# Node weights and degree roots prepared inside the gathering stage, expert weights loaded from the tail's sync program, the offsets table given a semaphore of its own

### What is the reference?

```python
# graph layer, 6250 nodes x 256, 206250 edges (the kernel's sizes)
es, ev = ys[dst], yv[dst]                       # gathered rows
ns = segment_sum(mid_s, src); nv = segment_sum(mid_v, src)
dn = rsqrt(maximum(deg, 1.0))                   # deg: edges of each node
ns, nv = ns * dn[:, None], nv * dn[:, None, None]
os_ = ns @ w2_s * inv2 + sc_s                   # inv2 = 1 / sqrt(128)
ov = einsum('nud,uv->nvd', nv, w2_v) * inv2 + sc_v
...                                             # each divided by its rms, times g
x = x + gnn + mixer
# experts
xf = layernorm(x)
logits = mean(xf, rows) @ Wr + br               # softmax, capacity, softmax
top_w, top_i = top_k(routing, 2)
h = gelu(einsum('nd,edf->enf', xf, W1) + b1)
y = einsum('enf,efd->end', h, W2) + b2
x = x + layernorm(sum(top_w * y[top_i]) + xf)
```

### What was edited?

- In the gathering stage `w2` gets a tile of its own. SyncE loads it at the first `finish` hook and copies its parts around at the `middle` hook; VectorE scales it at the first `join` hooks. The root and the reciprocal of the degrees are done at the `middle` hooks.
- The first table, `offs`, gets its own semaphore, and SyncE starts its loads on that alone; the other engines wait for the other tables as before. The tile `x_t` moves to `region_c`, and `junk` shares the place of `lane`.
- The tail's sync program loads the last norm's vectors, waits for the chosen experts' numbers, and loads their weights into tiles at the place where `phase_experts` expects them. The tail's other semaphore counts follow.

```diff
@@ phase_gather
+    w2 = e.w2 = ar.take(4, P)
-    mix_t, x_t, bres = ar.take(D), ar.take(D), ar.take(D)
-    junk = ar.take(D // 2).bitcast(BF16)
+    mix_t, x_t, bres = ar.take(D), big.take(D), ar.take(D)
+    junk = lane.bitcast(BF16)
...
-            for n, table in enumerate((offs, here, ahead, behind, to)):
-                sp.dma_start(table[0:1], e.plan_d[n:n + 1]).then_inc(pl_ld, 16)
+            sp.dma_start(offs[0:1], e.plan_d[0:1]).then_inc(offs_ld, 16)
+            for n, table in enumerate((here, ahead, behind, to)):
+                sp.dma_start(table[0:1], e.plan_d[n + 1:n + 2]).then_inc(pl_ld, 16)
             sp.dma_start(lows, e.plan_d[5:6].broadcast_to([P, TW * P])).then_inc(pl_ld, 16)
             sp.dma_start(bres, io["b_res"].broadcast_to([P, D])).then_inc(pl_ld, 16)
-            sp.wait_ge(pl_ld, PLAN * 16 + 16)
+            sp.wait_ge(offs_ld, 16)
...
             def finish(u, g):
+                if g == 0 and isinstance(u, int) and u == 0:
+                    sp.dma_start(w2, io["w_node2"]).then_inc(w2_ld, 16)
...
             def middle(_, g):
+                if g == 0:
+                    sp.wait_ge(w2_ld, 16 + 16)
+                    sp.dma_start(w2[64:128, 0, 64:128], io["w_node2"][64:128, 2, 64:128]).then_inc(w2_ld, 16)
+                    sp.dma_start(w2[0:64, 3, 64:128], io["w_node2"][0:64, 1, 0:64]).then_inc(w2_ld, 16)
+                    sp.dma_start(w2[:, 1], io["w_node2"][:, 2]).then_inc(w2_ld, 16)
+                    sp.dma_start(w2[:, 2], io["w_node2"][:, 1]).then_inc(w2_ld, 16)
...
             def middle(_, g):                      # VectorE
                 if g == 1:
...
+                    link(dve.reciprocal(dn, dn))
...
             def join(u, g):                        # VectorE
+                if g == 0 and isinstance(u, int) and u == 0:
+                    dve.wait_ge(w2_ld, 16 + 16 * 5)
+                    dve.tensor_scalar(w2, w2, float(128 ** -0.5 / 8), None, ALU.mult).then_inc(w2_rdy, 1)
+                if g == 1 and isinstance(u, int) and u == 0:
+                    dve.wait_ge(w2_rdy, 1)
+                    dve.tensor_scalar(w2[64:128, 3], w2[64:128, 3], INV_SQRT3, None, ALU.mult).then_inc(w2_rdy, 1)
...
             def middle(_, g):                      # ScalarE
                 if g == 0:
                     act.wait_ge(ft_sq, NT)
+                    act.activation(dn, e.deg[:], ACT.Sqrt).then_inc(gam_a, 1)
@@ phase_tail
+    f1, f2, fb1, fb2, lng, lnb = expert_weights(ar)
+    w2, dn = e.w2, e.dn
...
-            sp.dma_start(w2, io["w_node2"]).then_inc(w_ld, 16)
...
-            sp.wait_ge(w_ld, 16 + 16)
-            (the four copies of w2's parts)
...
+            sp.dma_start(lng, io["ln_g"].broadcast_to([P, D])).then_inc(f_ld, 16)
+            sp.dma_start(lnb, io["ln_b"].broadcast_to([P, D])).then_inc(f_ld, 16)
+            sp.wait_ge(v, B0 + 34)
+            chosen = [sp.value_load(e.pick[0:1, n:n + 1], min_val=0, max_val=NE - 1) for n in range(2)]
+            for n, ex in enumerate(chosen):
+                sp.dma_start(f1[:, n], io["ffn1"][bass.ds(ex, 1)]...).then_inc(f1_ld, 16)
+            for n, ex in enumerate(chosen):
+                sp.dma_start(f2[:, n], io["ffn2"][bass.ds(ex, 1)]...).then_inc(f_ld, 16)
+                sp.dma_start(fb1[:, n], io["ffb1"][bass.ds(ex, 1)]...).then_inc(f_ld, 16)
+                sp.dma_start(fb2[:, n], io["ffb2"][bass.ds(ex, 1), :]...).then_inc(f_ld, 16)
...
-            dve.wait_ge(a, 1)                      # VectorE
-            link(dve.reciprocal(dn, dn))
-            dve.wait_ge(w_ld, 16 + 16 * 5)
-            scale = float(128 ** -0.5 / 8)
-            dve.tensor_scalar(w2, w2, scale, None, ALU.mult).then_inc(w_rdy, 1)
-            dve.wait_ge(w_rdy, 1)
-            dve.tensor_scalar(w2[64:128, 3], w2[64:128, 3], INV_SQRT3, None, ALU.mult).then_inc(w_rdy, 1)
...
-            act.activation(dn, e.deg[:], ACT.Sqrt, bias=0.0).then_inc(a, 1)
@@ phase_experts
-            chosen = [sp.value_load(...)]          # and the ten loads, now in the tail
```

More of the change, by code:

```diff
@@ L172, in setup @@
     e.C = e.sb("region_c", [P, 2 * NP])
-    e.arena = Arena(e.sb("scratch", [P, 14300]), 14300)
+    e.arena = Arena(e.sb("scratch", [P, 14304]), 14304)
     e.ident = e.sb("ident", [P, P])
@@ L1199, in phase_gather @@
     y = [big.take(TP, D) for _ in range(TP)]
+    w2 = e.w2 = ar.take(4, P)
     ident = e.ident
     S = e.sem
+    offs_ld, w2_ld = S("offsets_ld"), e.part_ld[0]
+    w2_rdy = e.w2_rdy = S("w2_ready")
     pl_ld, ln_i, consts = S("plan_ld"), S("lane_iota"), S("zeros_and_lane")
@@ L1209, in phase_gather @@
     io = e.io
-    mix_t, x_t, bres = ar.take(D), ar.take(D), ar.take(D)
-    junk = ar.take(D // 2).bitcast(BF16)
-    nf2, o2, gam, dl, th = (e.stat[:, k] for k in (3, 9, 10, 6, 7))
+    mix_t, x_t, bres = ar.take(D), big.take(D), ar.take(D)
+    junk = lane.bitcast(BF16)
+    nf2, o2, gam, dl, th, dn = (e.stat[:, k] for k in (3, 9, 10, 6, 7, 0))
+    e.dn = dn
     ft_ld, ft, ft_sq, ft_st, gam_v, gam_a = (S(n) for n in (
@@ L1285, in _ @@
             dve.wait_ge(consts, 2)
-            dve.wait_ge(pl_ld, PLAN * 16 + 16)
+            dve.wait_ge(pl_ld, PLAN * 16)
             def sources(h):
@@ L1367, in middle @@
                 if g == 1:
-                    dve.wait_ge(gam_a, 2)
+                    dve.wait_ge(gam_a, 3)
                     link(dve.tensor_scalar(nf2, nf2, MIN_NORM, None, ALU.max))
                     link(dve.reciprocal(dl, nf2))
+                    link(dve.reciprocal(dn, dn))
                 if g == 3:
-                    dve.wait_ge(gam_a, 3)
+                    dve.wait_ge(gam_a, 4)
                     link(dve.tensor_scalar(th, th, MAXN, None, ALU.min))
@@ L1376, in join @@
             def join(u, g):
+                if g == 0 and isinstance(u, int) and u == 0:
[4 more added lines that the diff above has]
+                    dve.tensor_scalar(w2[64:128, 3], w2[64:128, 3], INV_SQRT3, None, ALU.mult).then_inc(w2_rdy, 1)
                 if g == 2:
-                    dve.wait_ge(gam_v, 7)
+                    dve.wait_ge(gam_v, 8)
                     dve.wait_ge(ft_ld, 32 * u + (16 * NT + 32))
@@ L1392, in _ @@
         def _(act):
-            act.wait_ge(pl_ld, PLAN * 16 + 16)
+            act.wait_ge(pl_ld, PLAN * 16)
             def dot(it, k):
@@ L1450, in _ @@
                 clear(e.banks[k]).then_inc(cleared, 1)
-            pe.wait_ge(pl_ld, PLAN * 16 + 16)
+            pe.wait_ge(pl_ld, PLAN * 16)
             def window(it, k):
@@ L1471, in _, with expert_weights @@
             ring_steps(pe, nothing, nothing, nothing, (window, 0))
+def expert_weights(ar):
+    return ar.take(2, 2, FF), ar.take(2, 4, D), ar.take(2, 4), ar.take(2, D), ar.take(D), ar.take(D)
 def phase_tail(nc, e):
@@ L1478, in phase_tail @@
     ar.reset()
-    w2 = ar.take(4, P)
+    f1, f2, fb1, fb2, lng, lnb = expert_weights(ar)
+    w2, dn = e.w2, e.dn
     own = ar.take(G7, D)
     aggT = ar.take(2, 512)
-    dn = ar.take(NT)
     junk = ar.take(D).bitcast(BF16).rearrange("p (k d) -> p k d", k=2)
@@ L1499, in phase_tail @@
     xc = e.C[:, :].rearrange("p (c n) -> p c n", c=2)
-    w_rdy, v, a, p, c_rdy = (S(n) for n in ("w2_ready", "route_vec", "route_act", "route_pe", "route_const"))
+    w_rdy = e.w2_rdy
+    f_ld, f1_ld = e.part_ld[2:4]
+    v, a, p, c_rdy = (S(n) for n in ("route_vec", "route_act", "route_pe", "route_const"))
     own_ld, OWN0 = e.stored, 32 * (NT // G7)
     x_ld, X0, NX = e.conv_st, 16 * (N // 512 + 1), NCH
-    w_ld, r_ld = e.part_ld[0:2]
+    br_ld, r_ld = e.part_ld[0:2]
     t_done, aT, prod, g_rdy, sq, roots, norms = (S(n) for n in (
@@ L1509, in phase_tail @@
     b_t, b_r, b_x, b_sum = (e.banks[n:n + 2] for n in (0, 2, 4, 6))
-    B0 = 1
+    B0 = 0
     with nc.Block() as block:
@@ L1526, in _ @@
                 load_own(i)
-            sp.wait_ge(w_ld, 16 + 16)
[L1528 to L1533, removed]
+            sp.dma_start(wr, io["wr"].rearrange("(k p) n -> p k n", p=P)).then_inc(br_ld, 16)
+            sp.dma_start(br[0:1], io["br"]).then_inc(br_ld, 16)
             for i in range(NT):
@@ L1539, in _ @@
                     load_own(i + G7)
+            sp.dma_start(lng, io["ln_g"].broadcast_to([P, D])).then_inc(f_ld, 16)
[3 more added lines that the diff above has]
+            for n, ex in enumerate(chosen):
+                sp.dma_start(f1[:, n], io["ffn1"][bass.ds(ex, 1)].rearrange("o (k p) f -> p (o k) f", p=P)
+                             ).then_inc(f1_ld, 16)
+            for n, ex in enumerate(chosen):
+                sp.dma_start(f2[:, n], io["ffn2"][bass.ds(ex, 1)].rearrange("o (f p) d -> p (o f) d", p=P)
+                             ).then_inc(f_ld, 16)
+                sp.dma_start(fb1[:, n], io["ffb1"][bass.ds(ex, 1)].rearrange("o p f -> p (o f)")).then_inc(f_ld, 16)
+                sp.dma_start(fb2[:, n], io["ffb2"][bass.ds(ex, 1), :].broadcast_to([P, D])).then_inc(f_ld, 16)
             for k in range(G7):
@@ L1615, in _ @@
```

(16 more changed lines are left out.)

### Where does the old version spend its time?

How to read it: one execution, slowest core, us unless ns; L and a number is a source line. 1 busy time by engine, 2 the same in 40 slices (tenths; PEclk the granted TensorE clock), 3 DMA queues, 4 the chain that set the end, 5 groups by cost and what they waited for, 6 DMA issues and landing times. The chain is left out here.

```text
span 4841.4 us, 107094 instructions
## 1 busy us (share of the span) xinstructions
PE 4165.7 (86%) x16332; PEld 2294.3 (47%) x16333; DVE 3775.9 (78%) x9505; ACT 3255.1 (67%) x10357; POOL 3329.7 (69%) x3494
## 2 busy tenths in 40 slices
PE   4888989878888888858888888888888888888998
PEld 3676555566666666623333332233323233336566
DVE  8766666688888888858888888888888888878123
ACT  5455333368888888637887877777777777768222
POOL 4777777777777777767777777777777777752500
PEclk9999999999999999979999999999999999999999
DMA  4444444444444444347777777777777777753000
GB/s 135 134 156 157 151 149 149 148 139 138 137 136 135 137 138 137 127 139 218 221 222 218 223 220 219 220 220 228 227 226 226 225 224 224 223 168 99 31 17 27
DMA packets 525166, 807.21 MB, mean 167 GB/s; under 512 B 168839, under 2 KB 297991, under 8 KB 525068
## 3 DMA queue, kind: packets, MB, share of 16 engines
q0 software_dynamic: 159744, 441.38, 28.9%
q1 hardware_dynamic: 365324, 364.73, 25.7%
HBM read 530.89 MB, written 274.87 MB: 166 GB/s over the span
## 5 line engine op out<-in xcount | busy, mean ns | idle before, releaser
L1275 POOL DMA_INDIRECT region_c<-y_d,scratch x1712 | 1665.7, 973 | 541.2 <-issue 407.8
L536 POOL DMA_INDIRECT sorted_d<-scratch x1616 | 1562.3, 967 | 550.6 <-issue 496.2
L1465 PE MATMUL ring<-region_c,scratch 128*128 128x512 f32 x3424 | 1707.3, 621 | 269.3 <-DVE region_c L1357 267.3
L1042 PE MATMUL ring<-scratch 128*128 128x256 f32 x3232 | 884.1, 400 | 184.8 <-DVE scratch L627 100.2
L1465 PEld LDWEIGHTS ring<-region_c,scratch 128*128 128x128 f32 x3424 | 584.1, 190 | 901.4 <-issue 901.4
L1402 ACT ACTIVATE bank<-region_c,scratch 128x64 f32<-128x64 f32 x3424 | 958.8, 303 | 26.6 <-DMA region_c<-y_d,scratch 25.1
L1411 ACT ACTIVATE acc<-ring x857 | 508.3, 593 | 455.7 <-ACT acc L1411 219.1
L1042 PEld LDWEIGHTS ring<-scratch 128*128 128x128 f32 x3232 | 580.1, 193 | 438.0 <-DVE scratch L627 151.8
L1402 ACT ACTIVATE scratch<-region_c,scratch 128x64 f32<-128x64 f32 x1712 | 574.1, 335 | 0.0
L1320 DVE TENSOR_TENSOR region_c<-region_c,scratch 128x384 f32<-128x384 f32 x856 | 471.8, 551 | 0.0
L1334 DVE TENSOR_TENSOR region_c<-bank,scratch 128x384 f32<-128x384 f32 x856 | 470.5, 550 | 0.0
(11 more groups left out here) (307 smaller groups left out, 6362.9 us busy)
## 6 DMA issues: line engine op xcount, KB each, us to landing
scratch<-sorted_d SPq DMA_DIRECT2D x856, 262.0 KB
region_c<-y_d,scratch POOLq DMA_INDIRECT x1712
sorted_d<-scratch POOLq DMA_INDIRECT x1616
region_c<-conv_d SPq DMA_DIRECT2D x49, 384.0 KB
conv_d<-acc SPq DMA_DIRECT2D x72, 256.0 KB
scratch<-mix_d SPq DMA_DIRECT2D x98, 128.0 KB
mix_d<-scratch SPq DMA_DIRECT2D x98, 128.0 KB
scratch<-in_a_dram SPq DMA_DIRECT2D x101, 64.0 KB
```

What stands on the lines that cost most here:

```text
L536: pool.indirect_dma_start(e.sorted_d, bass.IndirectOffsetOnAxis(ap=idx[:, slot:slot + 1], axis=0), rows[:, slot], None).then_inc(put[slot] ...
L1042: mm = pe.matmul(bank_w[s][:, k * D:(k + 1) * D], h2T[h][:, q * P:(q + 1) * P], w3z[:, k], start=True, stop=True)
L1275: pool.indirect_dma_start(y[k][:, t], None, e.y_d, bass.IndirectOffsetOnAxis(ap=pay[k][:, t, DST:DST + 1].bitcast(U32), axis=0)).then_inc( ...
L1465: mm = pe.matmul(e.ring[:, bass.ds(now, 512)], hot[k][:, t], msg[k][:, t], start=False, stop=(t % 2 == 1), skip_group_check=True)
```

### How long did it take before?

| what | us |
|---|---|
| median of three runs | 4848.25 (4845.57 to 4848.5) |
| the profiled execution's own time | 4843.25 |
| its span | 4841.4 |
| TensorE busy | 4165.7 (86%) |
| VectorE busy | 3775.9 (78%) |
| GpSimd busy | 3329.7 (69%) |
| ScalarE busy | 3255.1 (67%) |
| all DMA, mean | 167 GB/s |

### What was predicted before the run?

The prediction took loads that stall every engine at three seams as the cost, with GpSimd setting the gathering's pace. It summed 9 + 3 + 2.4 - 1 = 13.4 us saved, so 4835 us, range 4828 to 4841 us.

### Faster or slower?

Run time stayed within half a per cent, down by 0.28%.

The changed kernel takes 4833.61 us, median of nine runs (4827.51 to 4837.58). The kernel before, in nine runs that include the three shown above, takes 4846.52 us (4845.57 to 4853.21). The ratio is 0.9972 with a 95% interval of 0.9962 to 0.9982: faster by 0.28%, about 13 us. The profiled execution of the changed kernel has a span of 4831.7 us against 4841.4, 9.7 us less.

What follows compares the result with a forecast made beforehand.

Steps and rivals of the forecast that it cites:

- The tail: At the tail's start, TensorE's 11.04 us idle before its first product with w2 goes; 9 us won after part comes back.
- the part that comes back: In the tail, time returned: the square root's table load of 1.28 us between first tiles, and 0.7 us for late mixer rows.
- The start of the gathering: SyncE's first edge load, 4.9 us after the last table load, waits for the offsets alone: 3 us won.
- The start of the experts: Of 3.9 us from ready numbers to first weight load, about 1.5 us of reading stays: 2.4 us won.
- The charge of 1 us: In the gathering, about 1.1 us of added VectorE work and four more SyncE issues, mostly vanishing behind GpSimd: 1 us lost.
- The way to end slower: Gathering loop loses 1% of its pace through moved tiles or late edge loads: 22 us more, about 4857 us.
- the three seams: Starts of tail, gathering and experts, where every engine stands still for a load: 9, 3 and 2.4 us won.

### Why was the prediction right, and where its reasons were not?

The main cause of the measured gain is that TensorE no longer waits for w2 at the start of the tail. Before, its first product with w2 came 12.1 us after the stage's start, after 11.04 us of idle time; in the changed kernel it comes after 1.5 us, and the stage up to the experts' numbers shrank from 135.8 to 127.2 us. With this part alone, the preparation of w2 and of the degree roots inside the gathering stage, the kernel took 4822.58 us against 4832.21 us for the kernel before beside it. That is a ratio of 0.9982 (0.9973 to 0.9991), out of 0.9972 (0.9962 to 0.9982) for the whole change.

The trace of the kernel before shows what the wait was made of. The last copy of w2's parts was issued at 4349.15, 8.1 us into the tail, behind four broadcasts of gains and five loads of rows, and VectorE could scale w2 at 4352.50. TensorE's first product with w2 followed at 4353.23, and VectorE's first addition of mixer rows at 4360.48:

```profile
4349.15 0.43 SPq L1531 DMA_DIRECT2D scratch<-in_w_node_dram  x1
...
4352.50 0.43 DVE L1564 TENSOR_SCALAR scratch<-scratch 128x512 f32<-128x512 f32 x1 [9.37 <-DMA scratch<-in_w_node_dram]
...
4360.48 0.60 DVE L1580 SCALAR_TENSOR_TENSOR acc<-acc,scratch 128x64 f32<-128x64 f32 x2
```

The idle time also cost something afterwards. TensorE's granted clock (the third number from the end in a row of windows) was 0.50 from 4344 to 4356, the lower of its two levels (1.2 of 2.4 GHz). The first product took 2.08 us there, against 1.13 us in the changed kernel, where the grant was 1.00.

```profile
4353.00:4354.00 1.00, 0.77 (x3) 0.77 (x4) 0.18 (x1) 0.00 (x0) 0.00 (x0) 0.50 0.00 0
```

Point by point:

- **The tail, predicted 9 us, measured 8.6 us.** The size held, the reason for the part that comes back only in part. The prediction put 1.3 us on the square root's table load and 0.7 us on late mixer rows. The trace of the changed kernel shows VectorE idle for 4.60 us at the third tile for rows of sc_d (the term added to the product with w2), which the prediction did not have, and then 1.1 us for the mixer's first rows. The last of these waits to end is the mixer's: the addition of its first rows began 11.2 us after the tail's start, 8.2 us earlier than before (19.4 us), though the first product with w2 came 10.6 us earlier. So the mixer's rows were late, as predicted, and later than predicted. Both delays come from what stands ahead in the queue: the broadcasts of the gains g_s and g_v go out before these rows. The kernel before sent them in the same place, where their slow passage fell within the wait for w2. With the broadcasts left out both waits were gone, the mixer's addition began after 7.9 us, and the tail took 125.0 us, 2.2 us less than in the changed kernel; part of this can be the four issues that are saved. What the table load costs is not settled: without the broadcasts VectorE stood 1.62 us for the first root, which had to wait for the table, and with them that time lies within the longer waits.
- **The start of the gathering, predicted 3 us.** The first gather comes 3.4 us earlier. The first pair of profiles seemed to lose it again, since the gathers took 2196.7 instead of 2193.7 us from first to last. A difference of 3 us is what executions differ by: two kernels with the same gathering loop, profiled on one chip, took 2184.8 and 2188.3 us. The eight profiles range from 2184.8 to 2196.7 us, but part of that range may be the chips', since the kernel before takes 4846.52 us where the first pair ran and 4832.21 and 4835.19 us where the others did. Putting the wait for all tables back made the changed kernel slower by 4.0 us in the medians (4826.52 against 4822.56 us, and only one run of the faster kernel reached into the times of the slower) and the stage longer by 2.8 us, with gathers of 2189.8 and 2189.9 us.
- **The start of the experts, predicted 2.4 us, measured 2.1 us** (from 9.2 to 7.1 us between the end of the numbers' conversion and TensorE's first product) in the first pair; in the second profile of the changed kernel it was 6.6 us. The issue of the first weight load moved by the full 2.4 us; the weights then took 5.6 instead of 5.2 us to the product. In time, the expert loads moved alone gave a ratio of 0.9994 (0.9985 to 1.0003), which by itself is not clear of no change.
- **The charge of 1 us for the work added to the gathering was neither seen nor excluded.** On one chip the gathers took 2184.8 and 2188.3 us in kernels with this work and 2187.0 and 2187.9 us in kernels without it, so a cost of a microsecond can hide in the spread. The prediction counted four more issues on SyncE; the change adds five, the load of w2 and the four copies. Its reason, that GpSimd's own issue sets the pace there, fits the page and was not tested: for 407.3 of GpSimd's 539.2 us of idle time before the gathers, the profile names nothing that it waited for.
- **The way to end slower, a loop that loses 1% of its pace, did not come about**: six later profiles, four of them with the moved tiles and the added issues, lie between 2184.8 and 2189.9 us.

The sum, 13.4 us, met a measured difference of about 13 us, and its range held the time; on another chip the same two kernels differed by 12.6 us. That the sum is so close owes something to luck. In the first pair of profiles the three seams give 8.6, 3.4 and 2.1 us, 14.1 us together, where the prediction had 14.4 us before its charge, and some of these are uncertain by a microsecond or more. The spans of that pair differ by 9.7 us only: the first stage ended 1.0 us later though its operations are the same, and the gathers took 3.0 us longer.

The Trainium skill's page "DMA: Bandwidth & Descriptors" says under "Specifications" that transfers of 512 bytes and more are needed for line rate, and under "Queues, rings and completion order" that each DMA engine takes the descriptors of a ring in order. The trace agrees with both so far as it can: while rows of 256 bytes were in the queue the DMA moved 18 GB/s, and rows of sc_d issued behind them took up to 5.7 us to land, against a median of 2.1 us. That page of the Trainium skill gives 27% overhead for a descriptor of 256 bytes ("Why small descriptors are slow"). The fall from 182 to 18 GB/s seen here is far larger, and the measurement decides; that all 128 partitions read the same 256 bytes may be part of it, which no run here separates.

### What carries over to other kernels?

Where every engine waits for a preparation that depends on nothing recent, do it inside the long stage before, on an engine with slack: here 8.6 us of a wait of 11 us were won. Then look at what was hidden under that wait, since the next transfers in the queue now set the start; small broadcasts ahead of the first tiles' rows are such a case. A short wait for a transfer does not mean that the transfer was nearly in time: the mixer's rows cost 1.1 us of waiting only because another wait stood before them. Executions of a stage of 2200 us differ by some 3 us, so judge a change of that size by the marks at its own seam and by a pair of kernels run side by side, and not by one pair of spans.

### What did the runs show of the hardware that I had not expected?

- Four broadcasts of 64 floats to 128 partitions, 128 KB in all, were issued from 4342.40 to 4344.24, and GpSimd's wait for them ended at 4350.26: 6.0 us after the last issue, with the DMA at 18 GB/s in the middle.
- VectorE's wait of 4.6 us and TensorE's of 2.7 us behind it are longer than the 2.2 us by which the tail shrank without the broadcasts, though TensorE paid a second time in the changed kernel. Its granted clock was 1.00 in the windows up to 4351.5, of whose last 2 us it was busy for 0.24 us, and 0.53 in the next 2 us, close to the lower of its two levels, 1.2 of 2.4 GHz; the eight products from 4351.26 took 1.74 us against 1.06 us before the wait. Without the broadcasts the clock was 1.00 in all windows shown.
- Loading the square root's table took 1.28 us between two tiles, from 4347.17, and the first root followed at 4348.46. The Trainium skill's page "ScalarE: Activation LUTs" gives the load as about 1283 ns and a drain of about 1380 ns with it, under "What ACT_TABLE_LOAD costs". The trace agrees on the load, and shows no drain after it, nor before it: ScalarE's operation ahead ended at 4347.15.
